# Products of zeros beside a count's further rounds, and weight-tile evictions and one group's rows in another order

**Profiler page.** The page is one execution under the profiler, slowest core; times in us unless marked ns, Lnnn a source line. Parts: engine busy times, 40 slices in busy tenths (PEclk is TensorE's granted clock), DMA queues, the critical chain, the costliest instruction groups (busy, mean ns, idle before and its releaser), DMA issues.

```text
span 501.0 us, 9600 instructions
## 1 busy us (share of the span) xinstructions
PE 465.9 (93%) x2748; PEld 392.9 (78%) x2748; DVE 399.5 (80%) x967; ACT 326.6 (65%) x783; POOL 178.8 (36%) x173
## 2 busy tenths in 40 slices
PE   3999999998979889989999999999999999999994
PEld 2778788788845567758788888886999999999984
DVE  5848745466885679866788888679999999999986
ACT  5276465613254678864887788448787877788771
POOL 2309400800400000000000000003799999999994
PEclk9989999999997999998999999999999999999997
DMA  8956232200122333322222221121111110100005
GB/s 307 370 211 208 81 112 64 84 1 2 26 80 51 92 92 93 88 82 66 65 65 66 80 81 34 31 77 33 32 33 31 33 34 31 32 12 3 1 1 204
DMA packets 34025, 38.74 MB, mean 77 GB/s; under 512 B 2350, under 2 KB 23246, under 8 KB 33968
## 3 DMA queue, kind: packets, MB, share of 16 engines
q1 hardware_dynamic: 33696, 37.69, 24.0%
q10 hardware_dynamic: 272, 0.36, 0.2%
HBM read 31.16 MB, written 6.89 MB: 76 GB/s over the span
## 4 chain that ended last, share of the span: by engine, by line
PE 67%; DVE 16%; issue 6%; ACT 6%; DVEq 3%; DMA 2%; SPq 0%; ACTq 0%
PE ps L1317 23%; PE ps L1590 20%; PE ps L1606 10%; PE ps L1416 5%; PE ps L1518 4%; DVE key_hot L1087 3%; PE ps L1307 1%; DVE lo_hot L1083 1%; PE ps L1333 1%; DMA raw_w<-in_L_mix_w_qkv 1%; PE ps L1455 1%; DVE stats L898 1%; PE ps L1404 1%; ACT raw_f L691 1%; DVE x_sb L1202 1%
## 5 line engine op out<-in xcount | busy, mean ns | idle before, releaser
L567 POOL TENSOR_TENSOR up_s<-gate_s,up_s 128x512 f32<-128x512 f32 (+2 forms) x33 | 36.1, 1093 | 211.2 <-DVE up_s L1245 211.2
L1590 PE MATMUL ps<-xnT_h,t_w 128*128 128x384 f32 (+2 forms) x264 | 94.1, 357 | 1.2 <-DVE gate_s L1245 0.9
L1590 PE MATMUL ps<-xnT_l,t_w 128*128 128x384 f32 (+2 forms) x264 | 92.8, 352 | 0.0
L576 POOL TENSOR_TENSOR accT<-down_s,accT 128x512 f32<-128x512 f32 (+2 forms) x62 | 68.0, 1098 | 10.1 <-ACT down_s L818 9.0
L1083 DVE TENSOR_TENSOR lo_hot<-iota,edge 125x256 f16<-125x256 f16 x122 | 51.3, 421 | 22.9 <-issue 13.3
L1317 PE MATMUL ps<-w_h,xnT_h 128*128 128x512 f32 (+1 forms) x160 | 67.3, 421 | 1.4 <-DVE xnT_l L925 1.4
L1317 PE MATMUL ps<-w_l,xnT_h 128*128 128x512 f32 (+1 forms) x160 | 64.7, 404 | 0.0
L1245 DVE SCALAR_TENSOR_TENSOR gate_s<-ps,sc,gate_s 128x512 f32<-128x512 f32 (+2 forms) x99 | 63.7, 643 | 1.1 <-ACT gate_s L818 0.5
L1317 PE MATMUL ps<-w_h,xnT_l 128*128 128x512 f32 (+1 forms) x160 | 64.4, 402 | 0.0
L1245 DVE SCALAR_TENSOR_TENSOR up_s<-ps,sc,up_s 128x512 f32<-128x512 f32 (+2 forms) x99 | 63.5, 642 | 0.0
L1087 DVE TENSOR_SCALAR key_hot<-iota,edge 125x320 f16<-125x320 f16 x244 | 62.1, 296 | 0.1
(11 more groups left out here) (165 smaller groups left out, 1030.6 us busy)
## 6 DMA issues: line engine op xcount, KB each, us to landing
piece<-in_L_ffn_w_gate SPq DMA_DIRECT2D x11, 256.0 KB, 3.7
piece<-in_L_ffn_w_up SPq DMA_DIRECT2D x11, 256.0 KB, 3.2
piece<-in_L_ffn_w_down SPq DMA_DIRECT2D x11, 256.0 KB, 4.0
raw_f<-in_L_ffn_w_gate SPq DMA_DIRECT2D x11, 256.0 KB, 2.9
raw_f<-in_L_ffn_w_up SPq DMA_DIRECT2D x11, 256.0 KB, 2.9
ternary_gate_up<-t_out SPq DMA_DIRECT2D x22, 128.0 KB, 2.9
raw_f<-in_L_ffn_w_down SPq DMA_DIRECT2D x11, 256.0 KB, 3.1
tb_w<-ternary_gate_up SPq DMA_DIRECT2D x11, 256.0 KB, 2.8
```

Source lines behind the costliest of these rows:

```text
L567: pool.tensor_tensor(up_s[:, full_of(t) % 3, 0:w], gate_s[:, full_of(t) % 2, 0:w], up_s[:, full_of(t) % 3, 0:w], ALU.mult).then_inc(hid_re ...
L576: pool.tensor_tensor(acc_rows(t, slot), down_s[:, (add_turn(t, slot) - 1) % 3, 0:c1 - c0], acc_rows(t, slot), ALU.add).then_inc(added, 1)
L1590: last = pe.matmul(group_rows(t, slot), t_w[:, j % 3, part, n, :], xnT[q][:, n, c0:c1], start=(q == 0), stop=(q == 1))
```

**Starting point.**

| | us |
|---|---|
| time, median of 3 (lowest to highest) | 499.73 (499.68 to 499.92) |
| the profiled execution: time | 502.86 |
| the profiled execution: span | 501.0 |
| TensorE busy | 465.9 (93%) |
| VectorE busy | 399.5 (80%) |
| ScalarE busy | 326.6 (65%) |
| GpSimd busy | 178.8 (36%) |

**Computes.**

```python
# x: 1250 x 512 float32; src, dst: 20000 edges, sorted by dst
xn = layernorm(x)
# graph layer
msg_sum = segment_sum(xn[src], dst, num_segments=1250)
deg = segment_sum(ones(20000), dst, num_segments=1250)
neigh = msg_sum / maximum(deg, 1)[:, None]
h = xn @ W_self + neigh @ W_neigh + b
h = where(h >= 0, h, 0.01 * h)
gnn = h / maximum(sqrt(sum(h * h, axis=1, keepdims=True)), 1e-12)
# linear attention with 8 heads
q, k, v = split(xn @ w_qkv)
qf, kf = elu(q) + 1, elu(k) + 1
mix = ((qf @ (kf.T @ v)) / (qf . kf.sum + 1e-6)) @ w_proj + b_proj
x = x + gnn + mix
# feed-forward; each weight is rounded to -1, 0 or 1 times a scale per group of 128
y = layernorm(x)
out = x + (silu(y @ q(w_gate).T) * (y @ q(w_up).T)) @ q(w_down).T
```

**Modification.** It does three things. In the count of group 0, TensorE makes six products of zeros, 128 columns each, into the same sums after each pair of a further round; the pair's buffer is handed back before them. ScalarE evicts the odd weight tile of a loop step (`turned`) ahead of `norm_of` and `rounded`, no longer behind them. VectorE builds the further rounds of group 12 and the first round of group 14 in the last step of the neighbour projection, ahead of `neighbours_low` for the last two tiles, no longer at the start of the message loop.

```diff
--- before.py
+++ after.py
@@ -261,6 +261,7 @@
 
         MIX_WINDOWS = {4: 0, 7: 1, 9: 2}
         HEAD_LEAD = 2
+        STEADY = 6
         P_WINDOWS = 3
         LOOP_WINDOWS = P_WINDOWS + NT - 1
 
@@ -777,12 +778,12 @@
                     ternary(LOOP_UNITS + 2 * s)
                 for w in beside[-2:-1]:
                     counts_out(w)
+                if s <= SCALED_FIRST:
+                    turned(LOOP_UNITS + 2 * s - 1)
                 if s >= 1:
                     norm_of(s - 1)
                 if s < SCALED_FIRST:
                     rounded(LOOP_UNITS + 2 * s + 2)
-                if s <= SCALED_FIRST:
-                    turned(LOOP_UNITS + 2 * s - 1)
                 if s < SCALED_FIRST:
                     ternary(LOOP_UNITS + 2 * s + 1)
                 for w in beside[-1:]:
@@ -1150,9 +1151,8 @@
                         tail_rows_of(w)
 
             for i in range(NT):
-                if i < NT - 1:
-                    tail_rows_of(P_WINDOWS + i)
-                    head_rows_of(P_WINDOWS + i + HEAD_LEAD)
+                tail_rows_of(P_WINDOWS + i)
+                head_rows_of(P_WINDOWS + i + HEAD_LEAD)
                 if i >= 1:
                     neighbours_low(i - 1)
             neighbours_low(NT - 1)
@@ -1219,8 +1219,9 @@
             for s in range(NT):
                 beside = loop_windows(s)
                 for w in beside[:-2]:
-                    tail_rows_of(w)
-                    head_rows_of(w + HEAD_LEAD)
+                    if w > LOOP_WINDOWS:
+                        tail_rows_of(w)
+                        head_rows_of(w + HEAD_LEAD)
                 if s >= 3:
                     normed_low_T(s - 3)
                 if s >= 2:
@@ -1435,6 +1436,9 @@
                         for u in range(PAIRS):
                             pe.wait_ge(tail_ready, r * PAIRS + (u + 1))
                             pair_counts(TAIL + PAIR * u).then_inc(tail_free, 1)
+                            for _ in range(STEADY if w == 0 else 0):
+                                pe.matmul(ps[:, bank, 0:P], zero16[:, :], zero16[:, :], start=False, stop=False,
+                                          skip_group_check=True)
                 turn[0] = end
                 pe.matmul(ps[:, bank, 0:2], zero16[:, :], zero16[:, 0:2], start=False, stop=True,
                           skip_group_check=True).then_inc(a_done, 1)
```

**Predicted.** TensorE was taken to set the pace, except VectorE in two counts and the message loop from about 244 to 298 us. Gains of 0.8 + 3.6 + 0.6 = 5.0 us gave 494.7 us, range 492.7 to 497.4.

**After the run.** Faster: a run takes 0.67% less time than it did.

| | before | after |
|---|---|---|
| time, median of 20 (lowest to highest), us | 499.97 (498.39 to 502.38) | 497.41 (493.08 to 500.43) |
| the profiled execution: time, us | 502.86 | 494.1 |
| the profiled execution: span, us | 501.0 | 492.3 |
| TensorE busy, us | 465.9 (93%) | 465.9 (95%) |
| VectorE busy, us | 399.5 (80%) | 399.2 (81%) |

The ratio of the times is 0.9933, with a 95% interval of 0.9904 to 0.9961: faster by 0.7%, or 3.3 us (the medians alone differ by 2.6 us; the ratio weighs all executions, and their means differ by 3.4). The 20 executions of the changed kernel lie in two bunches, with nothing between: 8 from 493.08 to 494.2 us, and 12 from 497.03 to 500.43 us. The mean clock that TensorE was granted, which the results list for every execution, is 0.992 to 0.997 in the 8 and 0.983 to 0.989 in the 12: in each long execution the clock fell for longer.

A forecast was written before the change was run, and what follows sets the result against it.

The forecast's parts named there:

- The rows of group 12, built inside VectorE's idle time: Before the message loop: building rows in VectorE's 3.56 us idle time removes TensorE's 2.12 us wait and 1.5 us half-clock cost; 3.6 us.
- The zeros hold the clock: Group 0's further rounds: six products of zeros per pair fill TensorE's gaps, winning 1.0 us; 0.8 kept after the last zeros' cost.
- The eviction ahead of the roundings: Message loop: weight-tile eviction no longer behind four roundings; nothing while VectorE sets the pace, 0.6 us where TensorE retakes the chain.
- The feed-forward stage keeps its length: Stage after the message loop: its length was claimed to stay the same.

**Why the prediction was right in direction and too high in gain.**

The prediction was 494.7 us, a gain of 5.0, with a range of 492.7 to 497.4. The 20 executions have a median of 497.41 us; the ratio of 0.9933, taken from the 499.73 us that the prediction set out from, gives 496.4 us, a gain of 3.3. The main cause of the gain is the one that was given: the one-hot rows of group 12, built ahead of the last neighbour rows, take 2.9 us off TensorE's way to the message loop, and with these rows alone put back nearly the whole gain was gone. A cost that the prediction did not see, a weight tile's load that lands late, takes about 5 us back in half of the executions. No execution of the 20 lies near 494.7: 8 lie from 493.1 to 494.2 us, 6.5 us below the kernel before on average, and 12 from 497.0 to 500.4 us. The measured time is a mixture of the two, and that it comes as near to the forecast as it does is in part luck.

- **The rows of group 12, built inside VectorE's idle time: right, and the main cause.** The prediction counted 2.1 us of TensorE's wait and 1.5 us at half clock behind it, 3.6 us. With these rows alone put back, the kernel took 498.41 us against 493.85 of the changed kernel beside it, and a ratio of 0.9988 against 0.9898. The traces before and after show 4.4 us from the last neighbour products to the first message products; with the rows put back and no fall of the clock it was (230.94 - 215.46) - (222.16 - 209.56) = 2.9 us. So 2.9 us are there either way, and the 1.5 us of half clock come on top only where the clock falls: behind the same wait of 2.1 us the next twelve products took 4.39 us in one execution and 2.89 in two others. The Trainium skill, "TensorE: Matmul & The Clock Gate", section "What's actually happening", says that the window in which the gate looks at TensorE runs freely and does not restart with a kernel; the two prices of one wait would fit that, but no run here shows the window.
- **The zeros hold the clock: right; that this is all that comes with them: not borne out, and this is the step that failed.** The prediction put them at 0.8 us: 1.0 won behind group 0, less what the last six cost. In the short executions they win more: without them half clock was back from about 148 to 155 us and the stretch took 1.7 us longer (1.2 against the trace of the kernel before), and the last six cost 0.34 us on the chain, about the 0.36 forecast. But half of the executions with the zeros (15 of 30) were over 496.5 us, and none of 10 without them; the ratios come out alike, 0.9898 (0.9842 to 0.9954) with and 0.9902 (0.9863 to 0.9941) without on the same chip. On the average of executions no gain from them is shown. That the zeros hold the clock only sometimes is not borne out: it stayed at its higher level beside group 0 in all seven traces of kernels with zeros, two of them of long executions.
- **What takes it back: one load of a weight tile that lands 2 us late beside group 2.** In one long execution, profiled with the rows put back, the load of tile 7 took 5.1 us and not 2.9, ScalarE waited 2.3 us for it, TensorE 3.1 us and not 0.9 for ScalarE, the clock fell to half, and the first twelve neighbour products took 5.1 us and not 2.95: 5.7 us in all. With the tile loaded twice, so that it is always late, by some 3 us, every one of ten executions was long, 498.06 to 502.28 us. With the loads of ten tiles cut to a quarter none of ten was (492.99 to 495.0 us). The granted clock of the changed kernel's 12 long executions, 0.983 to 0.989 against 0.992 to 0.997 in the 8 short ones, shows that TensorE's clock fell in them too. That makes the late load the cause of the long executions as far as these runs go; no long execution of the changed kernel itself was profiled, so where its clock fell was not seen.
- **Why the load is late: open.** In each of the four traces with a late load of tile 7 one instruction packet of 16 KB (16384 bytes) begins 1.1 to 2.5 us after the load's issue; in the seven others it begins 6.0 us after it or later, and the load takes 2.9 to 3.1 us, or 1.8 when cut short. The lateness is about 2 us for 256 KB and for 64 KB alike. But in these traces a packet begins within three microseconds of the issue of 48 other loads of weight tiles too, and 46 of them land after 3.4 us or less. So the packet has a part in it at most, and what else it takes was not found. The Trainium skill, "Runtime: NRT & Kernel Launch", section "Instruction fetch mechanics", says that an engine's instructions are fetched in blocks of 16 KiB by a DMA queue of its sequencer's own; the size agrees. The same section of the Trainium skill calls the cost of crossing into the next block mostly hidden; that agrees with those 46 loads, and no run here prices a fetch by itself. That the zeros bring packet and load together is likely by the counts, but most of those compare different chips, and how they would do it was not measured.
- **The eviction ahead of the roundings: right in sign, its size not clear of noise.** The prediction gave 0.6 us, and nothing while VectorE sets the pace. In two kernels with the loads of ten tiles cut to a quarter, the one with the eviction behind the roundings again took 494.25 us and the one with it ahead 493.73, and their traces differ by 0.8 us. Six waits of TensorE of 3.8 us went away, and five of 2.2 us, for a bias that ScalarE writes, came instead.
- **The feed-forward stage keeps its length: right.** The distance between the two traces is 8.6 us at 308.92 and 300.34 us and 8.7 at their ends.

One profiled execution of each kernel showed 8.7 us between them. 2.2 us of that arose ahead of the change, and the changed kernel's was an execution with the load on time. Neither trace could show what half of the executions pay.

**What to carry to other kernels.**

A wait that another engine's idle time can swallow was the part of the gain that every trace shows: look for rows that one engine builds behind a wait of its own, while another waits for them. A stretch that has been brought forward needs a look at what arrives there just in time: beside group 2 ScalarE was free for the tile at 169.40 us and began on it at 169.49 with the load on time, so nothing was in hand, and 2 us of lateness cost 5.7 in the one long execution profiled. And where executions lie in two bunches, one trace tells of one bunch: look at all the times before the rows.

**What the hardware showed that was not expected.**

One load of 256 KB landed 5.1 us after its issue and not 2.9, and one of 64 KB after 3.8 and not 1.8, each with one instruction packet of 16 KB that began 1.1 to 2.5 us after the issue; yet of 48 other loads with a packet within three microseconds of their issue, 46 landed after 3.4 us or less. In one late load most was through at 169.3 us, and about one engine, at 8 to 16 GB/s, went on to 171.3. TensorE's clock fell to 1.2 GHz behind a wait of 3.1 us in one execution and behind one of 2.1 us in another, and stayed at 2.4 GHz behind the same 2.1 us in two more, so that equal waits have different prices.
